# Last expert's outputs for batch 0 combined from SBUF by 0/1 products instead of through DRAM

**Profile.** How to read it: one execution, slowest core, us unless ns; L and a number is a source line. 1 busy time by engine, 2 the same in 40 slices (tenths; PEclk the granted TensorE clock), 3 DMA queues, 4 the chain that set the end, 5 groups by cost and what they waited for, 6 DMA issues and landing times.

```text
span 628.0 us, 9501 instructions
## 1 busy us (share of the span) xinstructions
PE 566.8 (90%) x3421; PEld 443.6 (71%) x3421; DVE 405.6 (65%) x981; ACT 329.9 (53%) x582; POOL 178.0 (28%) x196
## 2 busy tenths in 40 slices
PE   8899999999998379999386979999999999998987
PEld 3566666666754259999364857787878977896876
DVE  6788789889884522654179878965589556852430
ACT  5766665665666116666145356634475256543451
POOL 6113132451643633656530241014101040001100
PEclk9999999999999679999889889999999999998999
DMA  4475631432200444672220000000000000000000
GB/s 137 157 280 188 244 108 47 150 112 76 77 25 2 139 137 158 220 252 79 74 70 10 26 0 2 0 1 1 1 18 1 1 1 18 1 1 1 17 1 17
DMA packets 31966, 44.69 MB, mean 71 GB/s; under 512 B 4272, under 2 KB 18096, under 8 KB 31664
## 3 DMA queue, kind: packets, MB, share of 16 engines
q1 hardware_dynamic: 29328, 39.05, 19.2%
q0 software_dynamic: 2304, 4.74, 2.1%
q10 hardware_dynamic: 288, 0.30, 0.2%
HBM read 25.16 MB, written 18.91 MB: 70 GB/s over the span
## 4 chain that ended last, share of the span: by engine, by line
PE 70%; DVE 10%; ACT 8%; issue 6%; POOL 4%; DMA 1%; DVEq 0%; ACTq 0%; POOLq 0%; SPq 0%
PE ps L2086 7%; PE ps L1728 6%; PE ps L1744 5%; PE ps L1756 5%; PE ps L2012 5%; PE ps L2108 5%; PE ps L2109 4%; PE ps L2185 4%; PE ps L2189 4%; PE ps L2186 4%; PE ps L2112 4%; PE ps L2102 2%; DVE pm L1126 2%; PE ps L1731 2%; POOL xs_dram L581 1%
## 5 line engine op out<-in xcount | busy, mean ns | idle before, releaser
L1126 DVE TENSOR_REDUCE pm<-ps 128x4 f32<-128x512 f32 x160 | 103.4, 685 | 21.6 <-PE ps L1728 13.2
L724 ACT ACTIVATE PT<-ps 128x384 f32<-128x384 f32 (+1 forms) x192 | 91.7, 526 | 32.6 <-PE ps L1744 29.6
L595 POOL TENSOR_SCALAR_AFFINE_SELECT PT<-PT 128x512 f32<-128x512 f32 x64 | 39.9, 636 | 120.5 <-ACT PT L724 120.5
L1728 PE MATMUL ps<-KP,QS 128*128 128x512 f32 x160 | 67.8, 436 | 4.2 <-DVE pm L1126 2.7
L1744 PE MATMUL ps<-QM,KP 128*128 128x512 f32 (+3 forms) x256 | 65.4, 329 | 2.6 <-ACT PT L724 2.6
L1744 PEld LDWEIGHTS ps<-QM,KP 128*128 128x128 f32 x256 | 42.7, 189 | 20.9 <-ACT PT L724 13.3
L634 POOL DMA_INDIRECT ytok_dram<-zero,rowS x40 | 42.3, 1057 | 40.0 <-DVE rowS L1413 29.9
L570 POOL TENSOR_TENSOR rstd<-veps,mhalf 128x4 f32<-128x4 f32 x11 | 12.7, 1153 | 111.6 <-DVE veps L1037 110.8
L1527 DVE TENSOR_TENSOR_SCAN zero<-decay,OG 128x512 f32<-128x512 f32 x32 | 42.0, 1313 | 1.1
L1756 PE MATMUL ps<-PT,V 128*32 128x128 f32 (+3 forms) x512 | 41.5, 439 | 0.0
L1728 PEld LDWEIGHTS ps<-KP,QS 128*128 128x128 f32 x160 | 29.9, 188 | 15.3 <-DVE pm L1126 7.5
(11 more groups left out here) (319 smaller groups left out, 1385.6 us busy)
## 6 DMA issues: line engine op xcount, KB each, us to landing
qk_dram<-HL SPq DMA_DIRECT2D x8, 512.0 KB, 4.1
W<-in_eW SPq DMA_DIRECT2D x16, 256.0 KB, 3.6
QS<-qk_dram SPq DMA_DIRECT2D x15, 256.0 KB, 2.7
KP<-qk_dram SPq DMA_DIRECT2D x60, 64.0 KB, 2.7
xs_dram<-zero SPq DMA_DIRECT2D x4, 645.0 KB, 4.0
XS<-xs_dram SPq DMA_DIRECT2D x8, 322.5 KB, 3.0
qk_dram<-HL SPq DMA_DIRECT2D x8, 256.0 KB, 4.4
ytok_dram<-zero SPq DMA_DIRECT2D x4, 512.0 KB, 4.8
```

The costliest lines, as they stand in the source:

```text
L595: g.affine_select(out=diag, in_=diag, pattern=[[0, 4], [1, P]], compare_op=ALU.is_ge, fill=0.0, base=0, channel_multiplier=-1).then_inc(se ...
L724: act.activation(PT[:, i, a:z], bank[ROWB + n % KEYB][:, 0:z - a], ACT.Exp, scale=float(DK) ** -0.5).then_inc(exp_done, 1)
L1126: v.tensor_reduce(pm[:, t, k, :], bank[n % ROWB].rearrange("p (i n) -> p i n", n=P), AXX, ALU.max).then_inc(row_free[n % ROWB], 1)
L1728: mm = pe.matmul(to, QS[:, G % 2, t * P:(t + 1) * P], KP[:, G % 3, k, :, :].rearrange("p i n -> p (i n)"), start=True, stop=t != k)
```

**Timings so far.**

| what | value |
|---|---|
| median time | 630.96 us |
| time of the profiled execution | 629.7 us |
| its span | 628.0 us |
| busy share PE / DVE / ACT / POOL | 90% / 65% / 53% / 28% |
| 295 to 305 us, busy PE / DVE / POOL, granted clock | 8.27 / 4.82 / 6.73 us, 1.00 |
| 305 to 320 us, busy PE / DVE / POOL, granted clock | 6.51 / 5.51 / 5.67 us, 0.66 |

**Computes.**

```python
def _moe(x, Wr, W1, b1, W2, b2):
    Bsz, Sl, D = x.shape
    E = Wr.shape[1]
    T = Bsz * Sl
    capacity = max(1, int(T * CAPACITY_FACTOR / E))
    xt = x.reshape(T, D)
    probs_full = jax.nn.softmax(xt @ Wr, axis=-1)
    topv, topi = jax.lax.top_k(probs_full, TOPK)
    topv = topv / jnp.sum(topv, axis=-1, keepdims=True)
    onehot = jax.nn.one_hot(topi, E, dtype=x.dtype)
    rank = jnp.cumsum(onehot, axis=0)
    keep = (rank <= capacity).astype(x.dtype) * onehot
    w = jnp.einsum('tk,tke->te', topv, keep)
    h = jax.nn.gelu(jnp.einsum('td,edf->etf', xt, W1) + b1[:, None, :], approximate=False)
    y = jnp.einsum('etf,efd->etd', h, W2) + b2[:, None, :]
    out = jnp.einsum('te,etd->td', w, y)
    return out.reshape(Bsz, Sl, D)
...
x = x + _L0_attn_ref(_layernorm(x, axis=-1), ...)
x = x + _L0_ffn_ref(_layernorm(x, axis=-1), ...)    # _moe, 8 experts, top 2
x = x + _L1_attn_ref(_layernorm(x, axis=-1), ...)   # Wq, Wk, Wv, Wg: 128 x 1024, Wo: 1024 x 128
x = x + _L1_ffn_ref(_layernorm(x, axis=-1), ...)
```

**Change tried.** The last expert's outputs for tokens of batch 0 no longer go through DRAM: in `set_rows` their slots are sent to the spill area. Instead, VectorE compares the token number of each slot of the last expert with the numbers of batch 0's 512 tokens (a new part of the constants, loaded into a free buffer), which gives five 128x512 tiles of zeros and ones. TensorE multiplies each of them with the tile of outputs in `YS`, 20 products that add up in bank 1, and VectorE adds the result, weighted by `final_w`, to x (`combine_final`). The loads of batch 0 wait for the scatters up to expert 6 and for the tenth of eleven splits; the waits for the last expert's scatters move to batch 1's loads and ahead of the first use of the buffer that they read.

```diff
@@ -202,6 +202,8 @@
         ex = sb("ex", [P, NT])
         w1t = sb("w1t", [P, NT])
         wts = sb("wts", [P, 2 * NT])
+        final_oh = sb("final_oh", [P, 2 * TB])
+        final_w = sb("final_w", [P, TB])
 
 
         zero = sb("zero", [P, 10 * ROWN])
@@ -254,6 +256,7 @@
             XST = middle("XST", [P, 2, 2, SLOTS], F32R)
             W1H = middle("W1H", [P, 2, FF * P], F32R)
             spill = middle("spill", [P, E, ST])
+            kept = middle("kept", [P, ST])
             rowS = middle("rowS", [P, E, ST], U32)
             eb2 = middle("eb2", [P, E, P])
             HT = middle("HT", [P, 2, FF, SLOTS])
@@ -261,6 +264,9 @@
             whole.update({n: middle("whole_" + n, [P, FF * P]) for n in narrow})
             whole.update({n: middle("whole_" + n, [P, FF, FF * P]) for n in square})
 
+
+        of_first = [whole[n][:, h * SEQ:(h + 1) * SEQ] for n in ("Wv", "Wk", "Wg") for h in range(2)][0:ST]
+        first_tokens = whole["Wq"][:, 0:SEQ]
 
         wqp = VR[:, NT - 1, :]
         wkp = VR[:, NT - 2, :]
@@ -482,13 +488,15 @@
             def load_first():
 
                 sp.wait_ge(ys_out[0], 16 * ST * E // 2)
-                sp.wait_ge(ys_out[1], 16 * ST * E // 2)
+                sp.wait_ge(ys_out[1], 16 * ST * (E // 2 - 1))
+                sp.wait_ge(w_low, len(wide) + len(narrow) + 3)
                 for t in range(TB):
                     sp.dma_start(G[:, 0, 2 * t:2 * t + 2, :], of_tokens[0, t]).then_inc(rows_in[t], 16)
 
             def load_batch(b):
 
                 if b == 1:
+                    sp.wait_ge(ys_out[1], 16 * ST * E // 2)
                     sp.wait_ge(w_low, len(wide) + len(narrow) + 2 * len(square))
                 if b >= 2:
                     sp.wait_ge(combined, b - 1)
@@ -527,6 +535,9 @@
                         load_whole(n, 1)
                 if x in (2, 3):
                     load_whole(square[x - 2], (2, 4)[x - 2])
+                if x == 4:
+                    sp.wait_ge(w_low, len(wide))
+                    sp.dma_start(first_tokens, d["const"][:, N_CONST:N_CONST + SEQ]).then_inc(par_in, 16)
             load_first()
             for b in range(1, NB):
                 load_batch(b)
@@ -685,7 +696,7 @@
                 low_half(TURNED["x3", c], aT2)
         @block.scalar
         def _(act):
-            act.dma_start(const[:, :], d["const"]).then_inc(par_in, 16)
+            act.dma_start(const[:, :], d["const"][:, 0:N_CONST]).then_inc(par_in, 16)
             act.dma_start(cols[:, :], d["cols"]).then_inc(par_in, 16)
             act.wait_ge(par_in, 32)
             act.activation(identr[:, :], ident, ACT.Copy).then_inc(bfc, 1)
@@ -1225,6 +1236,8 @@
                     link(v.tensor_reduce(here[:, :], oh[:, :, :].rearrange("p (t k) e -> p (k e) t", k=2), AXX, ALU.add))
                     link(v.tensor_tensor(seen[:, :], seen[:, :], here[:, :], ALU.add))
                     v.tensor_copy(seenb[:, :], seen[:, :])
+                    if b == 0:
+                        v.tensor_copy(final_oh[:, :], oh[:, :, E - 1])
                     assert link.k == NLT, link.k
 
                 return add, stats_, variances, take_logits, choose, spread, ranks, place, count
@@ -1387,6 +1400,8 @@
             v.tensor_tensor(wb[:, :, 0], w1t[:, :], kb[:, :, 0], ALU.mult)
             gates(v.tensor_tensor(w1t[:, :], w1t[:, :], ex[:, :], ALU.mult))
             gates(v.tensor_tensor(wb[:, :, 1], w1t[:, :], kb[:, :, 1], ALU.mult))
+            gates(v.tensor_tensor(final_oh[:, :], final_oh[:, :], wts[:, 0:2 * TB], ALU.mult))
+            gates(v.tensor_reduce(final_w[:, :], final_oh[:, :].rearrange("p (t k) -> p t k", k=2), AXX, ALU.add))
             v.wait_ge(w1_in, 16 * 6)
             v.wait_ge(eb2_in, 16 * E)
 
@@ -1405,10 +1420,13 @@
             def set_rows(x, s, n):
 
                 v.wait_ge(xs_in[s], (n + 1) * 16)
-                v.scalar_tensor_tensor(out=spill[:, x, :], in0=XS[:, s, :, P], scalar=0.0, in1=spill_row[:, bass.ts(x, ST)],
-                                       op0=ALU.is_equal, op1=ALU.mult).then_inc(rows_set, 1)
+                outside = DUMP + SEQ if x == E - 1 else DUMP
+                v.scalar_tensor_tensor(out=spill[:, x, :], in0=XS[:, s, :, P], scalar=float(outside), in1=spill_row[:, bass.ts(x, ST)],
+                                       op0=ALU.is_lt, op1=ALU.mult)
+                v.scalar_tensor_tensor(out=kept[:, :], in0=XS[:, s, :, P], scalar=float(outside), in1=XS[:, s, :, P],
+                                       op0=ALU.is_ge, op1=ALU.mult).then_inc(rows_set, 1)
                 v.wait_ge(rows_set, 3 * x + 1)
-                v.tensor_tensor(spill[:, x, :], spill[:, x, :], XS[:, s, :, P], ALU.add).then_inc(rows_set, 1)
+                v.tensor_tensor(spill[:, x, :], spill[:, x, :], kept[:, :], ALU.add).then_inc(rows_set, 1)
                 v.wait_ge(rows_set, 3 * x + 2)
                 v.tensor_tensor(rowS[:, x, :], spill[:, x, :], plane_row, ALU.add).then_inc(rows_set, 1)
 
@@ -1458,6 +1476,10 @@
                         split_flat(n, len(wide) + 1 + i)
                 if x >= 4:
                     split_square(square[(x - 4) // 2], x % 2, len(wide) + len(narrow) + x - 3)
+                if x == E - 2:
+                    v.wait_ge(par_in, 48)
+                    for j in range(ST):
+                        v.tensor_scalar(of_first[j], first_tokens, XS[:, 1 - x % 2, j, P:P + 1], None, ALU.is_equal)
 
 
             link = Order(lC, 0, 0)
@@ -1483,6 +1505,14 @@
                     else:
                         link(ins)
 
+            def combine_final():
+
+                v.wait_ge(y_full, E + 2 + ST)
+                for t in range(TB):
+                    ins = v.scalar_tensor_tensor(out=tile_x(0, t), in0=bank[1][:, t * P:(t + 1) * P], scalar=final_w[:, t:t + 1],
+                                                 in1=tile_x(0, t), op0=ALU.mult, op1=ALU.add)
+                link(ins)
+
             def both_variances(c):
                 v.tensor_scalar(veps1[:, 0, c], mv1[:, c, 1], EPS, None, ALU.add)
                 return v.tensor_scalar(veps1[:, 1, c], mv1[:, c, 1], 1.0 + EPS, EPS * EPS, ALU.mult, ALU.add)
@@ -1607,6 +1637,7 @@
                 v.wait_ge(row_done, row + 1)
                 v.tensor_tensor(yo, yo, X[:, c * TB:(c + 1) * TB, :], ALU.add).then_inc(y_out, 1)
 
+            combine_final()
             combine(0, 0)
             input_stats(0, (0, 1)).then_inc(var_half, 1)
             combine(0, 1)
@@ -1618,6 +1649,7 @@
             v.wait_ge(rs_half, 3)
             input_apply(0, 0, u).then_inc(u_done, 1)
 
+            v.wait_ge(ys_out[1], 16 * ST * E // 2)
             for f in range(4):
                 attend(0, f)
             combine(1, 0)
@@ -2038,6 +2070,12 @@
                     for j in range(ST - 1):
                         row_tile(j, (2, 3))
                     row_tile(ST - 1, range(FF))
+                    for j in range(ST):
+                        pe.wait_ge(y_done, E + j + 1)
+                        for t in range(TB):
+                            mm = pe.matmul(bank[1][:, t * P:(t + 1) * P], of_first[j][:, t * P:(t + 1) * P], YS[:, s, j, :],
+                                           start=(j == 0 and t == 0), stop=(j == ST - 1), skip_group_check=True)
+                    mm.then_inc(y_full, 1)
 
             spare = identr[:, :].rearrange("p (a n) -> p a n", a=1).to_broadcast([P, 4, P])
 
@@ -2290,7 +2328,8 @@
     c[:, at + 1] = np.where(plane == 2, -1.0, 0.0)
     c[:, at + 2] = plane == 3
 
-    return c
+    first_tokens = DUMP + np.arange(SEQ)[None, :]
+    return np.concatenate([c, np.broadcast_to(first_tokens, (P, SEQ))], axis=1).astype(np.float32)
 
 
 def kernel(**inputs):
```

**Effect.** About level: a run takes 0.37% less time than it did.

The kernel after the change takes 627.19 us (median of 20 runs, 624.88 to 629.08) against 629.27 us before (20 runs). The ratio is 0.9963, with a 95% interval of 0.9950 to 0.9977: 2.3 us faster, 1.4 to 3.1. The three runs that gave 630.96 us before the change had been 1.7 us above the median of 20.

A forecast was written before the change was run, and what follows sets the result against it. GpSimd's scatter queue was taken as the bound: loads 6.3 us earlier, less 0.3 us for scatters beside them and 0.1 us for an extra VectorE operation, gave 630.96 - 5.9 = 625.1 us, range 622.8 to 628.2.

The forecast's parts named there:

- What bounds the stretch: From experts to batch 0's loads: GpSimd's scatter queue bounds; cutting expert 7's scatters brings the loads 6.3 us earlier.
- The 0.3 us put on scatters that run beside the loads: At batch 0's loads: the last expert's scatters still run beside them and may slow them, estimated at 0.3 us.
- The length of the products: On TensorE: the 20 added products take 2.4 us, priced by 2.94 us for 24 products, ending near 304.3.
- What is added should hide: Before batch 0's rows land at about 306.9: comparisons fit VectorE's idle 3.85 us, and weighted additions end near 306.2.
- the prediction's worst case of 632 us: Comparisons delay expert 6's scatters and bias additions, projections start at low clock: the 6 us and 1 us more lost.
- Everything up to the end moves with the loads: Behind batch 0's loads: the same chain follows, VectorE's 6.1 us and the idle products included, all starting 5.9 us earlier.
- the 6.15 us of 15 idle products: On TensorE behind batch 0's loads: the idle products take 6.15 us at their low pace and move with the loads.

**Why the direction was right and the size was not.**

**The outcome.** The change makes the kernel 2.3 us faster (1.4 to 3.1), where 5.9 us had been forecast. That is 0.37%, so the outcome that had a chance of 0.13 (within 0.5%) came, and not the one of 0.83 (faster by more). The time itself, 627.19 us, lies in the forecast range of 622.8 to 628.2 partly by luck: the forecast started from a median of three runs, 630.96 us, and 20 runs gave 629.27. The main cause of what is missing is that the 20 products take 4.6 us of TensorE's time and end at 307.86 us. The loads are issued later beside them, and even so the first loaded rows are there (308.45) before VectorE is through with the additions that wait for the products (309.06). So the products set the start of batch 0's normalisation. With these products alone left out, batch 0's first product of keys and values comes 3.1 us earlier (17.17 instead of 20.25 us after the last expert's first bias addition), and the kernel takes 0.9943 of the time before instead of 0.9963, though the intervals of these two overlap.

**What bounds the stretch: right.** The prediction said that the queue of scatters and the loads behind it bound this place. With only the early loads, and neither comparisons nor products, the loads are issued 6.27 us earlier, where 6.3 us had been forecast from the scatters, and the first product of keys and values comes 6.2 us earlier. The 0.3 us put on scatters that run beside the loads were enough: from the issue of the loads to the first addition it took 2.34 us in that kernel, against 2.11 before. With the change complete but for the old wait on all the last expert's scatters, the kernel is 0.46% slower than before. So the shortened wait is the whole gain.

**The length of the products: wrong, and the step that failed.** They were sized as 2.4 us, by a row with 24 matmuls of 128x128 f32 in 2.94 us, taken as 24 products. That row holds 12 products of the program: four tiles with two each and one with four. Each f32 product stands as two rows. The 20 new ones are 40 rows:

| | products | rows | time | a product |
|---|---|---|---|---|
| last expert, 300.44 to the start of the new ones at 303.23 | 12 | 24 | 2.79 us | 0.23 us |
| new ones, 303.23 to 307.86 | 20 | 40 | 4.63 us | 0.23 us |

The Trainium skill, page "FP8 and Floating Point Precision", section "TensorE Precision Notes", says that a true FP32 product takes four passes through the array. The traces agree in size: an fp32r matmul of 512 columns follows the one before it after 0.23 us at the full clock, and an f32 product of 128 columns, a quarter of them, takes 0.23 us as well.

**"What is added should hide": wrong.** The prediction also let most products run between the last expert's tiles. On TensorE they stand behind all of these, so they began at 303.23, not at the 301.9 that its sum implies; with the 2.2 us of length they ended 3.6 us later than forecast, and VectorE, which should have been done with the weighted additions at 306.2, began them at 307.89. The products also delayed the loads beside them, which the prediction had not considered: from the start of expert 6's last scatter to the issue of the loads it took 3.39 us with the products and 2.27 us without them. A fetch of 16 KB on an instruction queue comes with the products and falls into that time, so which of the two delays the landing stays open. Both effects together moved the first addition of loaded rows by 1.76 us. The comparisons fitted VectorE's idle time, but cost the loads 0.34 us, much less than the prediction's worst case of 632 us gave them (their own length, here 2.07 us, and the bias additions held up as well): expert 6's first two scatters took 1.84 and 1.20 us beside them and 1.76 and 0.96 us without. The Trainium skill has a rule for this in "SBUF — State Buffer", section "SBUF: two separate sides": GpSimd can't write the descriptors of its DMAs while VectorE runs an operation that uses both ports, as an f32 copy within SBUF does. The longer scatters agree with it, though the runs don't show the port itself. So does the last expert's first scatter after the change: it started during VectorE's f32 split of weights and took 1.70 us, to 0.83 us after the split's end, where the one before the change started 0.04 us ahead of the split and took 0.95.

**"Everything up to the end moves with the loads": wrong by 1.0 us.** From the first addition of loaded rows to the first product of keys and values it took 11.45 us before and 12.45 after. In its sum the prediction carried the 6.15 us of 15 idle products over at their low pace. It named the other case, idle products done early and projections at the low clock, only among the reasons for its worst case, and that part of it came. Before the change TensorE was idle for 9.8 us ahead of the idle products, the granted clock was 0.50, and they filled the time until the projections, which met a full clock. After the change they followed the new products at full clock, were through in 3.67 us, and TensorE then paused from 312.1 on, but for the transpositions. The granted clock fell to 0.50 from 317 to 320, under the first projections. With 26 instead of 15 idle products it stayed at 1.00 and the first product of keys and values came 1.55 us earlier (18.70 instead of 20.25 us after the last expert's first bias addition). The Trainium skill, page "TensorE: Matmul & The Clock Gate", section "What's actually happening", says that the clock has two levels and follows how busy the array has been of late; the trace agrees, with 1.00 up to the pause and 0.50 behind it.

**The sum.** Of the forecast of 5.9 us, 5.75 were there at the first addition of loaded rows in the kernel without the products. The products took 1.76 of them and the stretch behind that addition another 1.00, and 2.99 us were left in the profile. The measured whole, 1.4 to 3.1 us, is in agreement with that.

**What stays open.** The 26 idle products brought 1.55 us in the stretch and nothing that the whole time shows (0.9968 of the time before, 0.9951 to 0.9985, against 0.9963 for the change). In the profiled execution of that kernel the clock was low for longer further on, at 364 to 372 and 572 to 576 us, but that is one execution. The other kernels, too, came out slower in the whole than in the stretch: the change with the old wait put back by 1.6 us, the change without the products by 2.5, and without comparisons, products and additions by 1.6. That the side works (token numbers, one more operation for the row numbers) cost it was tried. Alone they gave a ratio of 1.0006 (0.9990 to 1.0022), and the 1.08 us by which that profile was longer in the stretch lay in one scatter that started 0.04 us after VectorE's split of weights. The early loads without the side works also gave less in the whole (4.3 us, 2.8 to 6.0) than in the stretch (5.92), which their interval still allows. No cause is shown. How the products, or the instruction fetch that comes with them, delay the landing of a scatter isn't either.

**What to carry to other kernels.**

Before a row of the trace is used as a price, count in the program how many operations it holds: an f32 product is two rows here, and a sum by "x24" was wrong by a factor of two. Where a wait is replaced by computed work, the work becomes a rival for the end of the wait, and has to be set against the moment at which the wait now ends, not against the one before. Idle products that keep TensorE's clock up are sized for one length of pause; whatever shortens the wait ahead of them moves their end, and the pause then lies behind them, where it costs the real work.

**What the runs showed of the hardware.**

- The issue of the loads, which waits for expert 6's last scatter, came 2.27 us after that scatter's start without the products beside it and 3.39 us with them (3.41 us with 26 idle products). With the products and the old wait, that scatter landed 3.0 us after its start, against 2.2 us before the change. GpSimd's own row had the same 0.96 us in all of these: the delay is in the landing.
- A scatter that started while VectorE ran its f32 split of weights (128x1024) ended 0.82 to 0.83 us after the end of the split, whenever it had started: 1.70 us long from 0.35 us into the split (the change), 2.00 us long from 0.04 us into it (side works alone). One that started 0.04 us ahead of the split took 0.95 us (before the change). In the two kernels that have the early loads without comparisons, products and additions the scatter started 0.02 and 0.03 us after the split's start and still took 0.96 and 0.95 us, and the split 1.28 instead of 1.22. A shift of some hundredths of a us is worth up to 1 us here.
- The place of a pause of TensorE counted more here than its length. Without comparisons and products, with 3.7 us of wait ahead of the idle products, the clock fell to 0.50 and was back at 1.00 when the projections began; with the wait gone and a pause behind the idle products of 312.1 to 316.7, broken by two short transpositions, it fell under the projections and cost 1.55 us, by the kernel that filled the pause.
- Nearly the same wait doesn't give the same clock. In the two kernels without comparisons, products and additions TensorE waited 3.73 and 3.49 us ahead of its 15 idle products; these took 5.27 us in one, where the clock rose between 309 and 310, and 6.42 us in the other, where it stood at 0.50 up to 312.
